# Attention with six places for gathered rows, its input stage with residuals and keys first and projections in two pairs of banks

### Which function is being tuned?

```python
q = rms(x @ Wq) * (1 + q_scale); k = rms(x @ Wk) * (1 + k_scale); v = x @ Wv
pos = kv_lens[:, None] + arange(32)
q, k = rope(q, pos), rope(k, pos)                 # 8 query heads, 4 key heads of 32
k_blocks, v_blocks = the cache of 4112 blocks of 16 tokens, with k, v written at
                     block_tables[pos // 16], offset pos % 16
allowed = (kpos <= pos) & (kpos > pos - 128)      # a window of 128 keys
o = softmax(where(allowed, q @ k_all.T / 16, -inf)) @ v_all
y = o @ Wo
x = x + ffn_of_an_eighth_of_the_tokens(y)         # W1 1024, gelu, W2
```

### What does the change do?

There are six places: two more lie in `mid`. The load of the feed-forward's weights, which went to `mid` before attention, is issued after the last copies out of those places. The wait for a place's copies moves from ahead of `old_rows(g)` to ahead of `new_rows(g)`, and GpSimd issues `turn_rows` one group later. In the input stage the two pairs of banks are used in turn by whatever projection is next, key parts and residual sums are put ahead of query parts, `kvrow` has four buffers in place of two, and GpSimd adds all pairs first and issues `old_rows(0)` and `(1)` behind the second scatter.

```diff
-QKV = [("k", 0), ("q", 0), ("k", 1), ("q", 1), ("k", 2), ("k", 3), ("q", 2), ("q", 3)]
+QKV = [("k", 0), ("k", 1), ("q", 0), ("k", 2), ("k", 3), ("q", 1), ("q", 2), ("q", 3)]
...
@@ -244,7 +244,8 @@
-        kvw = [x[:, 0:ROW].rearrange("p (o n) -> p o n", o=BLOCK) for x in (early, big)]
+        mid = sb("mid", [P, 6144])
+        kvw = [x[:, 0:ROW].rearrange("p (o n) -> p o n", o=BLOCK) for x in (early, big, mid)]
...
-        kvrow = [x.rearrange("p (t n) -> p t n", t=TPC) for x in (scr[:, 3072:4096], qkvs[1][:, 3072:4096])]
+        kvrow = [x.rearrange("p (t n) -> p t n", t=TPC)
+                 for x in (scr[:, 3072:4096], qkvs[1][:, 3072:4096], halves[0][:, 0:1024], halves[0][:, 1024:2048])]
...
-        def qkv_ps(kind):
-            banks = ps[:, 2:4, :] if kind == "q" else ps[:, 0:2, :]
+        def qkv_ps(kind, c):
+            bank = 2 * (NTH[kind, c] % 2)
+            banks = ps[:, bank:bank + 2, :]
...
+        LAST_MID = max(g for g in range(NT) if (g // 2) % 3 == 2)
+
         def window(g):
-            return (g % 2) * 64, (g // 2) % 2
+            return (g % 2) * 64, (g // 2) % 3
...
-            sp.dma_start(mid[:, 0:4096], a["l2w"][:, 1536:5632]).then_inc(s["l2w"], 16)
...
+            sp.wait_ge(s["into%d" % (LAST_MID % TPC)], turned(LAST_MID))
+            sp.wait_ge(s["gone%d" % (LAST_MID % TPC)], turned_later(LAST_MID))
+            sp.wait_ge(s["into%d" % ((LAST_MID - 1) % TPC)], turned(LAST_MID - 1))
+            sp.wait_ge(s["gone%d" % ((LAST_MID - 1) % TPC)], turned_later(LAST_MID - 1))
+            sp.dma_start(mid[:, 0:4096], a["l2w"][:, 1536:5632]).then_inc(s["l2w"], 16)
...
             def new_rows(g):
                 t = g % TPC
                 p0, half = window(g)
                 pool.wait_ge(s["gold%d" % t], 16 * (TPC + g // TPC + 1))
-                gather((early, big)[half][p0:p0 + BPT * WB, 0:ROW], newblk, new_i[0:BPT * WB, g:g + 1], s["gone%d" % t],
+                if g == TPC:
+                    for name in FIRST:
+                        pool.wait_ge(s[name], FIRST_DONE[name])
+                    for name, count in FIRST_LATER:
+                        pool.wait_ge(s[name], count)
+                elif g > TPC:
+                    pool.wait_ge(s["into%d" % t], turned(g - TPC))
+                    pool.wait_ge(s["gone%d" % t], turned_later(g - TPC))
+                gather((early, big, mid)[half][p0:p0 + BPT * WB, 0:ROW], newblk, new_i[0:BPT * WB, g:g + 1], s["gone%d" % t],
                        bounds_check=SEGS - 1, oob_is_err=False)
...
-            add_pairs(0)
-            add_pairs(1)
-            pool.wait_ge(s["turn_ps"], NBK + 2 * TPC)
-            old_rows(0)
-            old_rows(1)
-            add_pairs(2)
+            for c in range(NCH):
+                add_pairs(c)
...
             scatter_rows(0)
-            add_pairs(3)
-            pool.wait_ge(s["scattered"], 16 * TPC)
             scatter_rows(1)
-            pool.wait_ge(s["scattered"], 2 * (16 * TPC))
+            old_rows(0)
+            old_rows(1)
+            scatter_rows(2)
+            scatter_rows(3)
             pool.wait_ge(s["turn_ps"], NBK + NT)
             old_rows(2)
             old_rows(3)
-            scatter_rows(2)
-            scatter_rows(3)
 
             pool.wait_ge(s["scattered"], 16 * NT)
             for g in range(TPC):
@@ -1235,33 +1245,23 @@
             pool.wait_ge(s["gone0"], got_new(0))
             for q, (name, _) in enumerate(FIRST_LATER):
                 pool.dma_start(*rows_of(0, 1, q)).then_inc(s[name], 16)
+            old_rows(4)
             turn_rows(1)
+            old_rows(5)
             pool.wait_ge(s["qkv_end"], 1)
             nc.gpsimd.memset(pickw, 0.0).then_inc(s["qzero"], 1)
-
-            def next_rows(g):
-                t = g % TPC
-                if g == TPC:
-                    for name in FIRST:
-                        pool.wait_ge(s[name], FIRST_DONE[name])
-                    for name, count in FIRST_LATER:
-                        pool.wait_ge(s[name], count)
-                else:
-                    pool.wait_ge(s["into%d" % t], turned(g - TPC))
-                    pool.wait_ge(s["gone%d" % t], turned_later(g - TPC))
-                old_rows(g)
-
-            next_rows(TPC)
             turn_rows(2)
-            next_rows(TPC + 1)
-            new_rows(TPC)
+            new_rows(4)
+            old_rows(6)
             turn_rows(3)
-            next_rows(TPC + 2)
-            for g in range(TPC + 1, NT):
+            new_rows(5)
+            old_rows(7)
+            for g in range(6, NT):
                 new_rows(g)
-                turn_rows(g - 1)
+                turn_rows(g - 2)
                 if g + 2 < NT:
-                    next_rows(g + 2)
+                    old_rows(g + 2)
+            turn_rows(NT - 2)
             turn_rows(NT - 1)
...
                 if kind == "k":
-                    if c >= 2:
-                        act.wait_ge(s["scattered"], (c - 1) * (16 * TPC))
-                    nc.scalar.activation(kvrow[c % 2][:, :, KW:2 * KW], qkv_ps(kind)[:, :, KW:2 * KW], ACT.Copy)\
+                    nc.scalar.activation(kvrow[c][:, :, KW:2 * KW], qkv_ps(kind, c)[:, :, KW:2 * KW], ACT.Copy)\
                         .then_inc(s["v_ready"], 1)
...
             for kind, c in QKV:
                 norms(kind, c)
-                if kind == "k" and c >= 2:
-                    queries_out(c - 2)
-            queries_out(2)
...
+            dve_combined(1)
             heads("k", 0)
-            dve_combined(1)
-            heads("q", 0)
             heads("k", 1)
             dve_combined(2)
-            heads("q", 1)
+            heads("q", 0)
             dve_combined(3)
             heads("k", 2)
             heads("k", 3)
+            heads("q", 1)
             heads("q", 2)
             heads("q", 3)
...
                 pe.wait_ge(s["acc_used"], NCH + c + 1)
-                if c >= 1:
-                    pe.wait_ge(s["qklinks"], NTH[kind, c - 1] * QKLINKS + 1)
-                    pe.wait_ge(s["squared"], NTH[kind, c - 1] + 1)
-                if c >= 1 and kind == "k":
-                    pe.wait_ge(s["v_ready"], c)
+                if n >= 2:
+                    pe.wait_ge(s["qklinks"], (n - 2) * QKLINKS + 1)
+                    pe.wait_ge(s["squared"], n - 1)
+                    if QKV[n - 2][0] == "k":
+                        pe.wait_ge(s["v_ready"], QKV[n - 2][1] + 1)
...
             projections("k", 0)
             combine(1)
+            projections("k", 1)
             projections("q", 0)
-            projections("k", 1)
             combine(2)
+            projections("k", 2)
+            combine(3)
+            projections("k", 3)
             projections("q", 1)
-            combine(3)
-            projections("k", 2)
             pe.wait_ge(s["fint_sb"], 2)
             queries(0)
-            projections("k", 3)
+            projections("q", 2)
             queries(1)
-            projections("q", 2)
             projections("q", 3)
             queries(2)
```

More of the change, by code:

```diff
@@ L264, in build @@
         acol = scr[:, 2784:2800].rearrange("p (a s h) -> p a s h", a=4, s=2)
-        mid = sb("mid", [P, 6144])
         assert ROW + 7568 + shift_o <= 12800
@@ L1175, in old_rows @@
                 p0, half = window(g)
-                gather((early, big)[half][p0:p0 + BPT * WB, 0:ROW], a["cache"], win_i[0:BPT * WB, g:g + 1],
+                gather((early, big, mid)[half][p0:p0 + BPT * WB, 0:ROW], a["cache"], win_i[0:BPT * WB, g:g + 1],
                        s["gold%d" % (g % TPC)], bounds_check=NROWS - 1, oob_is_err=False)
@@ L1216, in scatter_rows @@
                         out=rows16, out_offset=bass.IndirectOffsetOnAxis(ap=tok_i[:, i:i + 1], axis=0),
-                        in_=kvrow[c % 2][:, t, :], in_offset=None, bounds_check=SEGS * BLOCK - 1, oob_is_err=False,
+                        in_=kvrow[c][:, t, :], in_offset=None, bounds_check=SEGS * BLOCK - 1, oob_is_err=False,
                     ).then_inc(s["scattered"], 16)
             scatter_rows(0)
-            add_pairs(3)
-            pool.wait_ge(s["scattered"], 16 * TPC)
             scatter_rows(1)
-            pool.wait_ge(s["scattered"], 2 * (16 * TPC))
+            old_rows(0)
+            old_rows(1)
+            scatter_rows(2)
+            scatter_rows(3)
             pool.wait_ge(s["turn_ps"], NBK + NT)
@@ L1386, in norms @@
                 squares = sqr[c % 2].rearrange("p (t n) -> p t n", t=TPC)
-                nc.scalar.activation(squares[:, :, n0:n1], qkv_ps(kind)[:, :, 0:n1 - n0], ACT.Square)\
+                nc.scalar.activation(squares[:, :, n0:n1], qkv_ps(kind, c)[:, :, 0:n1 - n0], ACT.Square)\
                     .then_inc(s["squared"], 1)
                 if kind == "k":
-                    if c >= 2:
-                        act.wait_ge(s["scattered"], (c - 1) * (16 * TPC))
-                    nc.scalar.activation(kvrow[c % 2][:, :, KW:2 * KW], qkv_ps(kind)[:, :, KW:2 * KW], ACT.Copy)\
```

(12 more changed lines are left out.)

### What did one profiled run look like?

How to read it: one execution, slowest core, us unless ns; L and a number is a source line. 1 busy time by engine, 2 the same in 40 slices (tenths; PEclk the granted TensorE clock), 3 DMA queues, 4 the chain that set the end, 5 groups by cost and what they waited for, 6 DMA issues and landing times.

```text
span 983.4 us, 16538 instructions
## 1 busy us (share of the span) xinstructions
PE 834.2 (85%) x5239; PEld 676.6 (69%) x5239; DVE 572.3 (58%) x1659; ACT 347.7 (35%) x1007; POOL 380.8 (39%) x405
## 2 busy tenths in 40 slices
PE   1999998954799997865397897979997989999997
PEld 1787776833698996854376786869456757777786
DVE  5647888462587885487386886761354443444243
ACT  3334452522233332112275776612243322222211
POOL 7200528165466775665454452000067002444000
PEclk9999999986999999879598998977998989999999
DMA  9234103768877552753676776100423103332222
GB/s 349 59 140 118 65 23 103 281 165 230 249 206 234 160 137 59 250 212 90 138 159 152 157 155 161 40 1 0 159 89 126 49 6 91 101 101 67 86 75 96
DMA packets 68179, 126.43 MB, mean 129 GB/s; under 512 B 20224, under 2 KB 50265, under 8 KB 65455
## 3 DMA queue, kind: packets, MB, share of 16 engines
q1 hardware_dynamic: 46783, 75.49, 25.8%
q0 software_dynamic: 20800, 47.76, 17.4%
q10 hardware_dynamic: 512, 2.13, 1.0%
HBM read 87.39 MB, written 43.30 MB: 133 GB/s over the span
## 4 chain that ended last, share of the span: by engine, by line
PE 57%; DMA 15%; DVE 11%; SPq 5%; issue 5%; ACT 4%; POOL 3%; DVEq 0%; POOLq 0%; ACTq 0%
PE ps L471 18%; PE ps L807 10%; PE ps L838 6%; DMA early<-newblk,new_i 3%; PE ps L817 3%; DMA early<-early 2%; SPq L1089 2%; DMA early<-big 2%; PE ps L828 2%; DMA mid<-sent_d 2%; PE ps L2270 2%; PE ps L2507 2%; PE ps L2286 1%; POOL sent_d L909 1%; PE ps L2552 1%
## 5 line engine op out<-in xcount | busy, mean ns | idle before, releaser
L909 POOL DMA_INDIRECT sent_d<-mid,slot_i x88 | 98.1, 1115 | 120.3 <-DVE mid L630 66.9
L851 ACT ACTIVATE early<-ps 128x256 f32<-128x256 f32 x134 | 51.5, 384 | 180.6 <-PE ps L817 177.8
L838 PE MATMUL ps<-early 96*128 (+1 forms) x346 | 97.1, 381 | 0.2
L869 DVE TENSOR_TENSOR early<-early,ps 128x96 f32<-128x96 f32 (+1 forms) x134 | 37.3, 278 | 95.6 <-ACT early L857 80.0
L900 POOL DMA_INDIRECT back_d<-early,mid x78 | 77.2, 990 | 34.5 <-issue 28.9
L505 DVE TENSOR_TENSOR hidl<-work,hidh 128x512 fp32r<-128x512 f32 (+1 forms) x56 | 38.8, 693 | 84.6 <-ACT hidh L498 84.6
L511 ACT ACTIVATE work<-ps 128x512 f32<-128x512 f32 (+1 forms) x56 | 33.4, 596 | 138.6 <-PE ps L471 138.5
L900 POOL DMA_INDIRECT back_d<-big,mid x39 | 38.4, 985 | 111.8 <-DVE big L883 109.4
L807 PE MATMUL ps<-big,early 128*128 x380 | 79.9, 333 | 0.8 <-DVE early L869 0.4
L807 PEld LDWEIGHTS ps<-big,early 128*128 128x128 f32 x380 | 67.5, 193 | 7.4 <-issue 2.5
L807 PE MATMUL ps<-early 128*128 x156 | 54.1, 469 | 4.8 <-ACT early L851 4.4
(11 more groups left out here) (436 smaller groups left out, 2108.2 us busy)
## 6 DMA issues: line engine op xcount, KB each, us to landing
mid<-sent_d SPq DMA_DIRECT2D x117, 130.0 KB
big<-back_d SPq DMA_DIRECT2D x16, 512.0 KB
early<-back_d SPq DMA_DIRECT2D x16, 256.0 KB, 3.1
early<-in_w SPq DMA_DIRECT2D x3, 1024.0 KB, 12.8
big<-in_gate SPq DMA_DIRECT2D x1, 3072.0 KB, 10.8
big<-in_up SPq DMA_DIRECT2D x1, 3072.0 KB, 16.2
early<-in_gu SPq DMA_DIRECT2D x1, 2816.0 KB, 10.3
big<-big SPq DMA_DIRECT2D x24, 96.0 KB
```

Source lines behind the costliest of these rows:

```text
L838: last = nc.tensor.matmul(ps[:, 6 + j % 2, 0:D], L.hTb[j % len(L.hTb)][0:f1 - f0, h * P:(h + 1) * P], L.down[0:f1 - f0, h, bass.ds(owners[ ...
L851: nc.scalar.activation(L.yTb[b % ring_y], ps[:, b % 2, 0:2 * P], ACT.Copy).then_inc(s["turn_sb"], 1)
L869: nc.vector.tensor_tensor(L.hb[j % ring_h], L.sgb[j % 2], ps[:, 2 + j % 2, F:2 * F], ALU.mult)\
L909: nc.gpsimd.indirect_dma_start(out=sent_d, out_offset=bass.IndirectOffsetOnAxis(ap=L.slot_i[:, i:i + 1], axis=0), in_=L.rows[c][:, t, n, : ...
```

### How long did it take before?

| what | value |
|---|---|
| time, median of 3 | 986.93 us (982.76 to 987.76) |
| profiled execution | 985.24 us, span 983.4 us |
| busy share of the span | PE 85%, DVE 58%, POOL 39%, ACT 35% |
| moved by DMA | 126.43 MB, mean 129 GB/s |
| chain that ended last | PE 57%, DMA 15%, DVE 11% |
| DMA early<-newblk,new_i in that chain | 3% |
| DMA early<-early, DMA early<-big in that chain | 2% each |

### What was expected?

The supply of keys and values was taken as the bound. Fifteen steps at 1.4 us less gave 21 us, the input stage's 3 us was given back to transfers slowing one another: 966 us, 8 times in 10 between 951 and 981.

### What happened to the run time?

New time over old: 0.9882, so faster.

| what | before | after |
|---|---|---|
| median of 4 executions, us | 985.51 (982.76 to 987.76) | 971.43 (967.68 to 975.34) |
| span of the profiled execution, us | 983.4 | 970.6 |
| first key transpose, us | 478.3 | 477.2 |
| last key transpose, us | 626.5 | 611.6 |

The ratio after to before is 0.9882, with a 95% interval of 0.9836 to 0.9929: so after is faster by 14 us. Executions over 1.5% above the fastest of their kernel count as slow; they are left out of the ratios, not of the medians.

The account below looks back on a forecast made before the run.

Parts of the forecast that it names:

- the supply of rows bounds attention: Attention: the supply of keys and values is the bound; groups begin 9.4 us apart, where compute alone needs 7.5.
- six places take the old gather off the route: Attention: only new rows, turn and issue remain, 28 us or 7 a group; compute's 7.5 then rules if DMA follows.
- The step per group: Attention: groups begin 8 us apart in place of 9.4; fifteen steps at 1.4 us less give 21 us.
- what transfers cost one another: Transfers that slow one another give back 3 us, as much as was counted for the input stage.
- GpSimd's order: Attention: it holds each turn behind the landing of the one two groups ahead, 16.93 us over two groups at worst.
- The weight load: The 2 MB load goes from the crowded lead-in to the tail, its matmul 50 us off; no separate gain given.
- The input stage: Ahead of attention: last keys roped earlier, new rows start sooner, queries end as late as before; 3 us, a guess.
- The way to the other side: Attention: earlier gathers only stretch turns; later queries and late weight load cost 5 us: 992 us; slower given 0.05.

### Why was the prediction right, with two terms mis-sized?

The forecast was 966 us, 951 to 981, faster by over 0.5% at 0.86; measured were 971.43 us beside 985.51, and 970.21 beside 983.70 in a second measurement: faster by 13.5 to 14 us.

**Main cause.** Each group's keys and values come by a serial route: cached ("old") rows are gathered into a place, newly written ("new") rows over them, and copies ("turns") lay them out for the engines. With two more places the old gathers no longer wait for copies to leave a place, so they start sooner; and the input stage ahead of attention got shorter. In the traces, four places need 143.8 to 148.2 us from the first to the last transpose of keys, six places 132.8 to 134.5, and 139.0 in one variant of the input stage. GpSimd stood 27.7 us for such copies ahead of the old gathers in before, and for none in two traces of after. With only the places changed the kernel took 977.13 us, with only the input stage 977.25, each beside 982.92 for before, and with both 970.21 beside 983.70. These medians give about half to each; the ratios (0.9967 and 0.9972 alone, 0.9880 together) leave neither half alone clear of the noise and don't add up, so the split is not settled.

**That the supply of rows bounds attention: right.** Before, the chain of waits in attention was made of one old gather, three gathers of new rows and four turns, with little compute before 596 us. After, VectorE sets the pace in about half of the stretch, by one of two traces. With half the bytes in the old gathers, before got 11.3 us faster and after only 4. With such light gathers the whole change was worth 5.3 us and not 13.5, which the shorter input stage (5.7 us by itself) about covers alone: so what the places save hangs on the old gathers.

**That six places take the old gather off the route: right in part.** In one trace of after no old gather is left in the chain of waits; in a second one stands there with 12.38 us, and GpSimd still waits 14.4 and 18.8 us for the landing of old rows, where before had 16.6. What went is the wait ahead of the gather, not the one behind it.

**The step per group: direction right, size too good.** I expected 15 steps shorter by 1.4 us, 21 us in all. The traces show 13.8 us less (148.2 to 134.4), about 0.9 us a group, and 11.5 less when the three traces of four places (145.4 on average) are set against the three of six in the change and its halves (133.9). In medians the places alone gave 5.8 us. The mis-sized term is what transfers cost one another, for which I had put 3 us. I let the DMA share rise from 0.70 to 0.82; it rose from 0.71 to 0.79 between 480 and 600 us, old rows landed in 10.7 us in place of 8.7, and the turns left in the chain took 17.23 and 18.86 us in one trace, 10.31, 14.87 and 18.45 us in the other. The 16.93 us that I had taken for a turn was already the longest of four (the others 10.00 to 10.37), so turns of 15 to 19 us are far more than they had mostly cost. With half the bytes in the old gathers, the stretch fell to 125.4 us, 8.0 us a group, which is the step that I had forecast for the full load.

**GpSimd's order: named as a bound, and no brake.** I named the wait of each turn behind the landing of the one two groups ahead, at worst. With GpSimd's half of each turn issued one group sooner, and so behind the landing of the one three groups ahead, the kernel took 972.00 us, the same as 970.21. With that half put ahead of the new rows it took 982.11 us, 11 to 12 us more than after, because the next gather then waits for a turn that waits for its own rows. No other order that was tried was better.

**The weight load: no term at all.** I placed it "from the crowded lead-in to the tail". Moved by itself it gave 982.22 us beside 982.92, no measurable difference.

**The input stage: too small, and for a wrong reason.** I counted 3 us, called a guess, and held that the queries end as late as before and that the first scores need them. With the input stage alone the queries end at 463.9 us in place of 471.1, new rows are gathered 64.1 us after the first sums in place of 68.5, and that kernel is 5.7 us faster by medians. Two things went unseen. A multiply of 128x512 on VectorE took 5.70 us in before, where 0.69 is the least, next to four sums of GpSimd in a row; VectorE is busy 19.36 of 20 us there (420 to 440 us), and 5 us of it are this excess. It stands in the chain of waits in all four traces with the old input stage (3.27 us in one, 5.69 to 5.70 in the others); with the new stage the longest such multiply of ten traces took 1.79 us. And the two pairs of banks let TensorE run ahead: with the banks tied to their kind again, after took 974.69 us, 4.5 more (6 by ratios). The errors, 3 us too little here and 7 (by the traces) to 15 (by the medians) too much for the places, partly cancel; the forecast came out 4 to 5 us too low, and that it came so near is in part luck.

**The way to the other side** was that earlier gathers only stretch the turns, and that later queries and the late weight load cost 5 us: 992 us. The stretching exists, but if it is what ate the rest of the forecast step, it took 7 of 21 us by the traces, not all. The queries ended sooner, and the load cost nothing measurable.

**Open.** The profiled executions give the places 11.5 us where medians give 5.8; the profile fell on the fastest of twelve executions for the kernel with places alone, and what varies from one execution to the next was not found. Part of it lies ahead of all that was changed: the first sums start between 394.3 and 401.8 us over the traces. Why the multiply lasted over four of GpSimd's instructions was not found, and whether the input stage's gain splits cleanly between it and the banks was not tried. Nor was a cheaper issue of the copies on SyncE, though SyncE's issuing fills the chain for 17 us ahead of the first long turn of after.

### What carries over to other kernels?

When buffers are added to take a transfer off a serial route, price the route's other transfers at the new load, not at the old: here the share of the DMA engines rose from 0.71 to 0.79 and most turns still on the route took 15 to 19 us, where most had been near 10, and 7 of the 21 us forecast did not come, by the traces, or more. And look at the waits again: a transfer that starts sooner is off the route only if it also lands in time. A transfer that is issued early is not free where something urgent is in flight: two gathers put into the input stage came with a load of 11.93 us in the chain, where the longest of after's second trace is 5.25, and with a kernel slower by 7 us (977.34). And when an engine's window reads nearly full, look for rows many times longer than their like before calling it work.

### What did the runs show of the hardware?

- SyncE needs 3.2 to 7.4 us to issue four direct copies of 96 or 80 KB between places of SBUF under load, GpSimd 2.4 to 2.5 us. All eight copies of a group on SyncE made the issue the limit: 9.2 us a group, and 998.31 us for the kernel where the split issue takes 970.21.
- One multiply on VectorE with two operands in SBUF took 5.70 us in place of 0.69 while four sums of GpSimd ran back to back for 4.93 us. It did so in three of four traces with the old order (3.27 us in the fourth) and in none of ten with the new (1.79 us at most). That the sums caused it is read from the overlap.
- Half of the bytes in the old gathers (2.9 MB less, of 126 MB in all) made before 11.3 us faster, while its DMA share from 480 to 600 us stayed at 0.72 beside 0.71. The gathers landed in 7.1 us in place of 8.7; that it was this landing, and that of the transfers beside it, which counted is argued from the route and not shown by itself.
- In one trace each: after 2.62 us of waiting, 32 of TensorE's matmuls ran at a granted clock of 0.81 on average and took 8.83 us; after 1.38 us of waiting the same 32 matmuls of another kernel ran at 1.00 and took 7.17 us.
